# A gated delta-rule attention loop: products padded to 128 rows, chunks written out per head

### What is the reference?

```python
# h = 8 heads, nh = 3 updates per step, d = dv = 128; here b = 16, t = 256, D = 256
q = _l2norm(short_conv(x @ Wq)) * d ** (-0.5)
k = _l2norm(short_conv(x @ Wk)); v = short_conv(x @ Wv)
beta = 2.0 * sigmoid(x @ Wb); g = -exp(A_log) * softplus(x @ Wa + dt_bias)
def step(S, inp):
    qt, kt, vt, bt, gt = inp
    S = S * jnp.exp(gt)[..., None, None]
    for i in range(nh):
        ki, vi, bi = (kt[:, :, i], vt[:, :, i], bt[:, :, i])
        kS = jnp.einsum('bhd,bhde->bhe', ki, S)
        S = S + bi[..., None, None] * (ki[..., None] * (vi - kS)[:, :, None, :])
    o = jnp.einsum('bhd,bhde->bhe', qt, S)
    return (S, o)
_, o = jax.lax.scan(step, S0, xs)
o = o * rsqrt(mean(o * o, -1) + 1e-05) * rms_weight * silu(x @ Wg)
return o.reshape(b, t, h * dv) @ Wo
```

### Which lines change?

Each tile that a product contracts over is given 128 partitions, and the added ones are set to zero once ahead of the loop (`gtri`, `zt`, `yc`, `yt`, `p2`, `upc`, `kd`, the lower rows of `up`; `suf3` gets 128 rows). The products then contract over all 128 rows; the engines that write these tiles write the same 96, 48 or 32 rows as before. For the product of `yt` and `xs` the rows of `xs` from 96 on hold another result, which meets zero rows of `yt`; the wait ahead of it now asks for all of those rows. The inverse's transposes stay at 96 rows. Each engine's loop goes over the 8 heads with its eight chunks written out, so chunk slices are constants, `keep` and `start` have one column for each chunk, and a wait for weights stands only in the chunk that first uses them.

```diff
-            t["keep"] = sb("keep", [P, IT + 2])
-            t["start"] = sb("start", [P, IT + 2])
+            t["keep"] = sb("keep", [P, NC_])
+            t["start"] = sb("start", [P, NC_])
-            t["suf3"] = sb("suf3", [C, P])
+            t["suf3"] = sb("suf3", [P, P])
...
-        gtri = sb("gtri", [C, B, C])
+        gtri = sb("gtri", [P, B, C])
-        zt = sb("zt", [R, B, R])
-        yc = sb("yc", [R // 2, B, R])
-        yt = sb("yt", [R, B, R])
-        p2 = sb("p2", [R, B, R // 2])
-        upc = sb("upc", [R, B, R // 2])
+        zt = sb("zt", [P, B, R])
+        yc = sb("yc", [P, B, R])
+        yt = sb("yt", [P, B, R])
+        p2 = sb("p2", [P, B, R // 2])
+        upc = sb("upc", [P, B, R // 2])
-        kd = sb("kd", [R, B, HD])
+        kd = sb("kd", [P, B, HD])
...
-        def pairs(eng, body):
-
-            with nc.Fori(0, IT // 2, engines=[eng.engine], hint_back_edge=True) as i:
-                for u in range(2):
-                    body(i * 2 + u, u)
+        def heads(eng, body):
+
+            with nc.Fori(0, H, engines=[eng.engine], hint_back_edge=True) as h:
+                for c in range(NC_):
+                    body(h * NC_ + c, c % 2, h, c)
...
-                    mm = pe.matmul(bank[:, 0:B], t["ones"][0:C, :], gtri[:, :, C - 1], start=True, stop=True)
+                    mm = pe.matmul(bank[:, 0:B], t["ones"][:, :], gtri[:, :, C - 1], start=True, stop=True)
-                    m = n if kind == "c" else it
+                    m = (c + 2) % NC_ if kind == "c" else c
-                        src = t["xnT"][:, h2, bass.ds(m % NC_, 1), :].rearrange("p a c -> p (a c)")
+                        src = t["xnT"][:, h2, m, :]
...
-                        if kind == "c" and a == 0:
-
-                            pe.wait_ge(S["w"], ((it + 2) // NC_ + 1) * 16)
-                        if kind == "g":
-                            pe.wait_ge(S["wg"], (it // NC_ + 1) * 16)
-                        item(kind, a, base + k[0], it + 2, it, u)
+                        if kind == "c" and a == 0 and c == NC_ - 2:
+
+                            pe.wait_ge(S["w"], (h + 2) * 16)
+                        if kind == "g" and c == 0:
+                            pe.wait_ge(S["wg"], (h + 1) * 16)
+                        item(kind, a, base + k[0], it + 2, it, u, c)
...
-                            lhs = up[0:R, u, b, 0:R] if lev > 0 else upc[:, b, :]
+                            lhs = up[:, u, b, 0:R] if lev > 0 else upc[:, b, :]
...
-                                lhs, rhs = yc[:, b, :], p2[0:R // 2, b, :]
+                                lhs, rhs = yc[:, b, :], p2[:, b, :]
...
-                                                  zt[:, 8 * g + j, :], ident[0:R, 0:R])
+                                                  zt[0:R, 8 * g + j, :], ident[0:R, 0:R])
...
-                    if g >= 2:
-                        pe.wait_ge(S["qs"], 4 * it + g - 1)
+                    pe.wait_ge(S["qs"], 4 * it + g + 1)
-                        mm = pe.matmul(XB[g][0:R, j * HD:(j + 1) * HD], yt[:, b, :], xs[0:R, b, :],
+                        mm = pe.matmul(XB[g][0:R, j * HD:(j + 1) * HD], yt[:, b, :], xs[:, b, :],
...
-                        mm = pe.matmul(SUB[g][:, j * HD:(j + 1) * HD], kd[:, b, :], xs[0:R, b, :],
+                        mm = pe.matmul(SUB[g][:, j * HD:(j + 1) * HD], kd[:, b, :], xs[:, b, :],
...
-                                         bias=t["start"][:, bass.ds(n, 1)])
+                                         bias=t["start"][:, (c + 2) % NC_:(c + 2) % NC_ + 1])
...
-                                  t["keep"][:, bass.ds(n, 1)], None, ALU.mult).then_inc(S["halo"], 1)
+                                  t["keep"][:, c:c + 1], None, ALU.mult).then_inc(S["halo"], 1)
...
+            dve.memset(up[R:, :, :, 0:R], 0.0)
+            dve.memset(p2[:, :, :], 0.0)
+            dve.memset(yt[R:, :, :], 0.0)
+            dve.memset(upc[R:, :, :], 0.0)
+            dve.memset(kd[R:, :, :], 0.0).then_inc(S["pad"], 1)
...
+            pool.memset(gtri[:, :, :], 0.0).then_inc(S["gpad"], 1)
+            pool.wait_ge(S["gpad"], 1)
...
-                pool.memset(zt[:, :, :], 0.0).then_inc(S["zc"], 1)
-                pool.memset(yc[:, :, :], 0.0).then_inc(S["zc"], 1)
+                pool.memset(zt[0:R, :, :], 0.0).then_inc(S["zc"], 1)
+                pool.memset(yc[0:R // 2, :, :], 0.0).then_inc(S["zc"], 1)
```

More of the change, by code:

```diff
@@ L221, in _ @@
             sel(tri3[:, :], [[1, R]], 0, -NH, ALU.is_ge)
-            step(pool.memset(t["suf3"][:, :], 1.0))
-            sel(t["suf3"][:, 0:R], [[-1, R]], 0, NH, ALU.is_gt)
+            step(pool.memset(t["suf3"][:, :], 0.0))
+            step(pool.memset(t["suf3"][0:C, :], 1.0))
+            sel(t["suf3"][0:C, 0:R], [[-1, R]], 0, NH, ALU.is_gt)
             step(pool.memset(t["qmask"][:, :], 1.0))
@@ L444, in attention @@
             "t1", "sn", "y", "xo", "silu", "osq", "oqs", "rt", "gtri", "qm", "diag", "qsq",
-            "og", "stored", "passed", "sp_passed", "gate", "ud", "ul", "lane", "lanes", "zd", "zc", "zl", "p2l", "yl", "upc")}
+            "og", "stored", "passed", "sp_passed", "gate", "ud", "ul", "lane", "lanes", "zd", "zc", "zl", "p2l", "yl", "upc", "pad", "gpad")}
         S["w"], S["wc"], S["wg"] = head["loaded"], head["loaded_c"], head["loaded_g"]
@@ L550, in _, with item @@
         def _(pe):
-            def item(kind, a, k, n, it, u):
+            def item(kind, a, k, n, it, u, c):
                 bank = pj[:, k_parity[0] % 2, :]
@@ L583, in grams @@
                     yield g
+            pe.wait_ge(S["pad"], 1)
             pe.wait_ge(S["w"], 16)
@@ L587, in _ @@
                 for k, (kind, a) in enumerate(FIRST):
-                    item(kind, a, n * NF + k, n, None, None)
+                    item(kind, a, n * NF + k, n, None, None, n - 2)
                 if n == 0:
@@ L592, in _, with body @@
                         pass
-            def body(it, u):
+            def body(it, u, h, c):
                 base = it * NS + N0
@@ L704, in body @@
                 pe.matmul(rms_ps, t["one_d"][:, :], osq[:, :], start=True, stop=True).then_inc(S["rms"], 1)
-            pairs(pe, body)
+            heads(pe, body)
         @block.scalar
@@ L710, in _, with item @@
             k_parity = [0]
-            def item(kind, a, k, n, it, u):
+            def item(kind, a, k, n, it, u, h, c):
                 bank = pj[:, k_parity[0] % 2, :]
@@ L732, in item @@
                         act.wait_ge(S["halo"], n + 1)
-                        act.wait_ge(S["wc"], 16 if it is None else ((it + 2) // NC_ + 1) * 16)
+                        if it is None:
+                            act.wait_ge(S["wc"], 16)
+                        elif c == NC_ - 2:
+                            act.wait_ge(S["wc"], (h + 2) * 16)
                     tile = ORDER[a]
@@ L743, in item @@
                         b = 4 * a + j
-                        ins = act.mul(kd[:, b, :], bank[0:R, j * HD:(j + 1) * HD], sm[:, u, 3, b:b + 1])
+                        ins = act.mul(kd[0:R, b, :], bank[0:R, j * HD:(j + 1) * HD], sm[:, u, 3, b:b + 1])
                 else:
@@ L767, in _ @@
                 for k, (kind, a) in enumerate(FIRST):
-                    item(kind, a, n * NF + k, n, None, None)
+                    item(kind, a, n * NF + k, n, None, None, None, n - 2)
                 for pos in range(TT):
@@ L779, in stream @@
                     for kind, a in items:
-                        item(kind, a, base + k[0], it + 2, it, u)
+                        item(kind, a, base + k[0], it + 2, it, u, h, c)
                         k[0] += 1
@@ L792, in body @@
                             act.wait_ge(S["p2"], NL2 * it + 2 * lev + g + 1)
-                            act.copy(p2[:, 8 * g:8 * g + 8, :],
+                            act.copy(p2[0:R, 8 * g:8 * g + 8, :],
                                      GW[g][0:R, 0:4 * R].rearrange("p (j c) -> p j c", j=8)).then_inc(S["p2l"], 1)
@@ L806, in body @@
                             act.wait_ge(S["ytt"], NY * it + 2 * lev + g + 1)
-                            act.copy(yt[:, 8 * g:8 * g + 8, :],
+                            act.copy(yt[0:R, 8 * g:8 * g + 8, :],
                                      GT[g][0:R, :, :].rearrange("p k (j r) -> p (k j) r", r=P)[:, :, 0:R]
@@ L827, in body, with halo @@
                 act.activation(rt[:, :], rms_ps, ACT.Sqrt, bias=t["eps_rms"][:, :]).then_inc(S["rt"], 1)
-            pairs(act, body)
+            heads(act, body)
         @block.vector
         def _(dve):
-            def halo(n):
+            def halo(n, c):
                 dve.wait_ge(S["conv"], NCV * n)
@@ L837, in halo, with conv @@
                                   raw[:, :, :, C:].rearrange("p t b w -> p (t b) w"),
-                                  t["keep"][:, bass.ds(n, 1)], None, ALU.mult).then_inc(S["halo"], 1)
-            def conv(pos, n):
+                                  t["keep"][:, c:c + 1], None, ALU.mult).then_inc(S["halo"], 1)
```

(39 more changed lines are left out.)

### What did one profiled run look like?

One profiled execution on the slowest core, in us unless ns is written; L12 is line 12 of the kernel. 1 busy time (PEld: TensorE's weight loads), 2 busy tenths in 40 slices (PEclk: granted clock), 3 DMA queues, 4 the chain that ended last, 5 costly groups with the idle time before them and its releaser, 6 DMA issues. The chain is left out here.

```text
span 5003.4 us, 90378 instructions
## 1 busy us (share of the span) xinstructions
PE 4420.9 (88%) x31444; PEld 3496.6 (70%) x31444; DVE 3277.9 (66%) x7389; ACT 2748.1 (55%) x5407; POOL 881.5 (18%) x713
## 2 busy tenths in 40 slices
PE   2799999999999999999999999999999999977994
PEld 1577777777777777777777777777777777765673
DVE  5777777776776776767777777677777767743011
ACT  2566665665655665656666666566566656622220
POOL 3111111111111111111111111111111111111002
PEclk8799999999998998989999999899899989988997
DMA  3000100010000100100000000100010001053222
GB/s 130 7 12 11 19 13 11 12 19 10 12 12 18 14 12 11 17 13 13 11 12 18 12 12 12 19 13 11 11 19 13 11 9 19 13 164 103 92 85 80
DMA packets 496222, 138.29 MB, mean 28 GB/s; under 512 B 419872, under 2 KB 480800, under 8 KB 495360
## 3 DMA queue, kind: packets, MB, share of 16 engines
q1 hardware_dynamic: 484992, 114.09, 11.1%
q0 software_dynamic: 4608, 12.59, 0.8%
q10 hardware_dynamic: 6272, 6.29, 0.4%
HBM read 76.17 MB, written 56.32 MB: 26 GB/s over the span
## 5 line engine op out<-in xcount | busy, mean ns | idle before, releaser
L849 DVE SCALAR_TENSOR_TENSOR cv<-raw,cw,cv 128x512 f32<-128x512 f32 x1386 | 1133.1, 822 | 34.0 <-ACT cv L736 1.4
L567 PE MATMUL pj<-xnT,w_h 128*128 (+1 forms) x1848 | 901.8, 618 | 109.1 <-ACT cv L736 104.1
L735 ACT COPY raw<-pj 128x512 f32<-128x512 f32 x462 | 273.6, 592 | 709.9 <-PE pj L567 700.8
L567 PEld LDWEIGHTS pj<-xnT,w_h 128*128 128x128 f32 x1848 | 327.3, 194 | 412.1 <-issue 267.2
L1010 DVE SCALAR_TENSOR_TENSOR xs<-tb,sm,xs 96x128 f32<-96x128 f32 x512 | 138.4, 339 | 596.9 <-PE tb L663 596.9
L748 ACT ACTIVATE xs<-pj,sm 96x128 f32<-96x128 f32 x1024 | 288.4, 365 | 213.0 <-PE pj L571 213.0
L1038 POOL TENSOR_TENSOR edx<-edx,qmask 96x512 f32<-96x512 f32 x66 | 83.4, 1264 | 1667.8 <-ACT edx L724 1647.7
L744 ACT ACTIVATE kd<-pj,sm 96x128 f32<-96x128 f32 x1024 | 289.1, 365 | 87.7 <-PE pj L571 87.7
L736 ACT ACTIVATE cv<-pj,cw 128x512 f32<-128x512 f32 x462 | 318.1, 689 | 0.0
L567 PE MATMUL pj<-xnT,w_g 128*128 x256 | 198.0, 918 | 113.2 <-ACT edx L724 113.2
L1050 POOL TENSOR_TENSOR og<-rt,gate 128x512 f32<-128x512 f32 x65 | 105.0, 1616 | 997.5 <-DVE rt L858 522.1
(11 more groups left out here) (275 smaller groups left out, 9577.6 us busy)
## 6 DMA issues: line engine op xcount, KB each, us to landing
o_dram<-og SPq DMA_DIRECT2D x64, 256.0 KB, 3.5
o_in<-o_dram SPq DMA_DIRECT2D x64, 256.0 KB, 4.9
zd_dram<-zl SPq DMA_DIRECT2D x65, 144.0 KB, 2.2
ud_dram<-up SPq DMA_DIRECT2D x520, 9.0 KB
zt<-zd_dram SPq DMA_DIRECT2D x520, 9.0 KB
w1s<-in_L_ffn_w SPq DMA_DIRECT2D x8, 1024.0 KB, 6.3
w2s<-in_L_ffn_w SPq DMA_DIRECT2D x8, 1024.0 KB, 9.9
w_h<-in_w_heads SPq DMA_DIRECT2D x9, 896.0 KB, 5.1
```

Source lines behind the costliest of these rows:

```text
L567: mm = pe.matmul(bank, w, src, start=(h2 == 0), stop=(h2 == KD_ - 1))
L735: act.copy(raw[:, tile, :, CS - 1:], bank)
L849: dve.scalar_tensor_tensor(out=cv[:, tile, :, :], in0=raw[:, tile, :, i:i + C], scalar=cw[:, tile, i:i + 1], in1=cv[:, tile, :, :], op0=AL ...
```

### What were the times without the change?

| | before |
|---|---|
| median of 3 runs | 5016.23 us (4988.15 to 5021.03) |
| the profiled execution, its time | 5005.16 us |
| its span | 5003.4 us |
| mean granted clock of TensorE | 0.914 |
| PE busy | 4420.9 us (88%), 31444 matmuls |
| PEld busy | 3496.6 us (70%) |
| DVE busy | 3277.9 us (66%) |
| ACT busy | 2748.1 us (55%) |
| POOL busy | 881.5 us (18%) |

### What happened to the run time?

Run time went down by 4.9%.

The kernel after took 4761.03 us (median of 4 runs, 4759.15 to 4764.46), the kernel before 5014.03 us (median of 4, 4988.15 to 5021.03). The ratio is 0.9505 with a 95% interval of 0.9471 to 0.954: faster by 5%, some 253 us. Nearly all of the gain lies in the loop over heads and chunks: from its first product of the outputs' mean square to its last it took 4120.6 us before (256.5 to 4377.1) and 3880.4 us after (259.5 to 4139.9), 240 of the 249 us by which the profiled spans differ. An iteration of that loop takes 65.4 us before and 61.6 us after in the mean, so the 66 to 70 us given above for the kernel before were too high. Nearly all of the gain is TensorE's clock.

A forecast was written before the change was run, and what follows sets the result against it. The prediction took TensorE and its granted clock to bound the loop over heads and chunks. From 5016 us it took off 145 for fewer clock falls and 10 for written-out chunks, giving about 4861 us, range 4700 to 5035 us.

The forecast's parts named there:

- What bounds the loop: Loop over heads and chunks: TensorE sets the pace, busy 921 of 1000 us, at a granted clock averaging 0.93.
- The main cause: 96- and 48-row products: if the granted clock follows the rows at work, not mere busy time, padding makes falls fewer.
- The padding costs nothing by itself: Padded products: no added time, 272 ns over 96 rows against 275 ns over 128; zeroes written once ahead of the loop.
- How much of the lower clock ends: TensorE between 140 and 4300 us: all falls gone would return about 290 us; about half taken, 145 us.
- other grounds: Part of the loop's falls come from waits for ScalarE and 32-row products, so only about half the gain was taken.
- dense stretches where nothing is waited for: Where the loop's clock falls were placed: 0.98 for ten us, then 0.57 for the next twelve.
- The written-out chunks, 10 us of gain: Loop body: written-out chunks replace register slices and waits; TensorE shows no visible back-edge gap, so 10 us gained.
- The stronger wait ahead of the products with xs: Ahead of the products with the transposed inverse: waits on copies ScalarE has done by then, so costs nothing.
- That the clock follows only the time in which TensorE is occupied: Rival for the loop's clock: padding does nothing, time stays near 5005 us; chance about 0.38.
- The loss of 10 us at each head by fetching a longer body: Rival at eight heads: fourfold body stalls all engines some 10 us each, about 5096 us; slower by over 1%, 0.08.

### Why was the prediction right, and where a term was off?

The forecast was 4861 us, within 4700 to 5035 us, with a chance of 0.55 for faster. The measured 4761 us lies inside this wide range and is faster, as forecast, but the forecast was 100 us too high. The mechanism was named; its size was guessed at half, and one small term of the sum brought nothing.

**What bounds the loop: right.** The prediction took TensorE and its clock as the bound. The gain of the profiled executions is 249 us of span. The span times the missing share of the clock is what the lower level cost, and it went from 430 to 185 us, which is 245 of them. Outside the loop only 9 us moved.

**The main cause, right and now shown: the granted clock follows the rows that the products run over, and the padding alone brings the time.** The prediction said so as a condition. With only the padding put into the kernel before, it took 4762.6 us, against 4761.0 us for the whole change and 4984 us for the kernel before on that chip. With the whole change but the products cut back to 96, 48 and 32 rows, it took 5119 us. The whole change and that cut kernel issue the same products of the same columns in the same order behind the same waits; at one place 12 us with 57 matmuls in each are followed by a clock of 0.59 with short rows and of 1.00 with padded ones.

**The padding costs nothing by itself: right.** A product of 48 columns took 248 ns over 96 rows and over 128. The prediction had compared two different products here, 272 ns over 96 rows and 275 over 128; the same one, the transposed inverse with the state product, took 273 ns before and after. The weight loads did not grow either: 165 ns over 96 and over 128 rows for the second doubling level. The Trainium skill, TensorE: Matmul & The Clock Gate, section LDWEIGHTS, says that loading weights takes time by columns and not by rows; the traces agree with these 165 ns.

**How much of the lower clock ends: this is the mis-sized term.** The prediction took half of the falls, 145 us of 290. By the clock's records TensorE stood at the lower level for 625 us of the loop before and for 157 us after; half of that is the cost, 312 and 79 us. So three quarters came back, 234 of the 240 us by which the loop became shorter. The step that failed is the guess that other grounds, waits and thin stretches, would keep half of the falls. It also placed the falls in dense stretches where nothing is waited for. Of the 115 before, 59 began at the gate's projection or the small product just ahead of it, between which TensorE waits for ScalarE; 50 began at the first doubling level of the inverse and 6 among the products of the state. After, the latter two places have 3 falls with 14 us where they had 56 with 389 us. The gate's projection kept 42 falls with 143 us, of 59 with 236. So the other grounds hold at this one place only, and even there the padding took part of the time away. The wait of 1.44 us ahead of the first doubling level is no such ground: with 128 rows a fall begins near it (from 3 us before the products behind it to 8 us after their start) in 4 of 57 iterations. Some gain did turn into waits: the waits of TensorE for VectorE's masked product rose from 48 us (38 times) to 88 us (64 times) in the loop. But the padding alone, with 47.5 us of them, was no faster, so this cost little.

**The written-out chunks, 10 us of gain: wrong.** With the padding they bring nothing: 4761.0 with them, 4762.6 us without. Without the padding, the kernel that has them, with the wide tiles and the stronger wait, is 135 us slower than the one before, at a clock of 0.885 against about 0.92. Its loss is in the clock again: the span times the missing share of the clock is 589 us against 430. It has 125 falls in the loop against 115, but longer ones, 44 of 10 us and more against 17. Why they are longer stays open. A candidate is the wait of 1.44 us ahead of the 48-row products, which comes in nearly every iteration, where the loop over pairs has a short one in every second (from 140 to 4300 us 61 waits with 84.9 us in all, against 38 with 48.0). The kernel before speaks against it: a fall begins as near to these products in 20 of 32 iterations with a wait of over 1 us, and in 30 of 31 with a shorter one. No run changed this wait alone.

**The stronger wait ahead of the products with xs: right,** as no idle time appears there in the trace after.

**The rivals.** That the clock follows only the time in which TensorE is occupied has fallen. Before, ten us in which it was busy for 10.00 were followed by twelve at 0.57, and the stretch answering to it is at 1.00 with padded rows. The whole change with short and with 128 rows is busy alike, for 8.91 and 8.96 of 12 us, and then 8.30 of 8.3 us at a clock of 0.59 and 8.34 of 8.4 us at 1.00. The Trainium skill, TensorE: Matmul & The Clock Gate, section What's actually happening, says that the gate is set by how busy the PE has been recently; taken as time occupied, that would have left the kernel near 5005 us, and the measurement decides that the rows count as well. The loss of 10 us at each head by fetching a longer body did not come: the padded kernels with and without the longer body differ by 1.6 us.

### What carries over to other kernels?

When TensorE is busy for nine tenths and yet its granted clock dips, look at the rows of the products around the dips: here short contractions were padded with zeroes that are written once, and the time of a product did not grow. Multiply the span by the missing share of the clock to see what is at stake, before trusting the busy share, which stayed at 88% either way. Then count the falls by place over the whole loop; the few stretches looked at ahead of the change showed a fall of the rarest place and passed over the commonest. Try such a padding alone: here a rewriting of the loop moved the clock the wrong way as long as the rows were short.

### What did the runs show that had not been expected?

- Zero rows keep the clock up as long as they are in the product: products with 96 or 48 live rows and zeroes below them ran at 1.00 in stretches where the same live rows alone had mean clocks of 0.53 to 0.59.
- Rewriting the loop, with short rows, cost 135 us. Of the 116 us by which the profiled spans differ, the clock took 159, and the rest of the span became 42 us shorter. With padded rows it cost nothing: 4761.0 against 4762.6 us.
- The kernels with short rows scatter more: 4961 to 5007 us over six executions of the kernel before, beside the experiments, and 5038 in a seventh, against 4759 to 4766 us over four with padding alone. The falls of the first come at three places of the iteration, 59 of 115 at the gate's projection; those of the second nearly all come there, 32 of 34.
